# State-space mixer with an MLP chain: exponents that read their clamp value from PSUM, token scalars read in place, one transpose bank, and a new hand-written order

## The diff under test

- `exponents` uses an instruction with two tensor inputs (`scalar_tensor_tensor`): row minus token scalar, then the larger of it and a second tensor, the first column of a PSUM bank `floor`, repeated along the row. The bank is filled with -80 once.
- The token scalar is read from `tokpar` in place. `stok`, its copy and the wait for it are gone.
- `floor` takes a PSUM bank, so `pt` has one bank in place of two: `tokens` waits for the copy of the block just before.
- The four lists on POOL, PE, ACT and DVE are in another order. On ACT, `silu_z(c,3)` comes between `decays(c,0,1)` and `decays(c,1,0)`, `silu_x(c,3)` after `decays(c,2,1)`, and both `decays` of block 3 in the next step. `w_hi` is for tile c+1 where it was for c+2.

```diff
--- before.py
+++ after.py
@@ -548,7 +548,6 @@
         ps = lambda name: ctx.enter_context(nc.psum_tensor("mix_" + name, [P, BLK], F32))
         sem = lambda name: ctx.enter_context(nc.semaphore("mix_" + name))
         dcol = sb("dcol", [P, 2, 1])
-        stok = sb("stok", [P, 2, TILES, HPT])
 
         oraw = sb("oraw", [P, 2, DM + 1])
         osc = sb("osc", [P, 2, DM])
@@ -559,7 +558,9 @@
         sqacc = sb("sqacc", [P, TOK])
         onesq = sb("onesq", [P, 2])
         pa = [ps(f"pa{i}") for i in range(2)]
-        pt = [ps(f"pt{i}") for i in range(2)]
+        pt = ps("pt")
+
+        floor = ps("floor")
         py = [ps(f"py{i}") for i in range(2)]
         po = [ps(f"po{i}") for i in range(2)]
 
@@ -568,10 +569,10 @@
         px_done, pz_done, conv0_done, tap1_done, tap2_done, conv_done, x_done, z_done = stages
         w_hi_done = sem("w_hi_done")
         w_split = sem("w_split")
-        stok_done = sem("stok_done")
         o_scaled = sem("o_scaled")
         xtok_done = sem("xtok_done")
         xtok_copied = sem("xtok_copied")
+        floor_set = sem("floor_set")
         arg_done = sem("arg_done")
         dec_done = sem("dec_done")
         g_done = sem("g_done")
@@ -667,19 +668,19 @@
                                    ALU.add).then_inc(sq_added, 1)
 
             def step(c):
+                times_g(c, 0, 0)
+                times_g(c, 0, 1)
                 add_square(c - 1, 1)
                 times_g(c, 1, 0)
                 times_g(c, 1, 1)
+                add_square(c - 1, 2)
                 times_g(c, 2, 0)
-                add_square(c - 1, 2)
                 times_g(c, 2, 1)
                 add_square(c - 1, 3)
+                w_lo(c + 2)
                 times_g(c, 3, 0)
-                w_lo(c + 2)
+                add_square(c, 0)
                 times_g(c, 3, 1)
-                times_g(c + 1, 0, 0)
-                times_g(c + 1, 0, 1)
-                add_square(c, 0)
 
             steps(step)
 
@@ -716,9 +717,9 @@
 
                 n = NB * t.c + b
                 pe.wait_ge(x_done, n + 1)
-                wait_past(pe, xtok_copied, n - 1)
+                wait_past(pe, xtok_copied, n)
                 for k in range(b * TPB, (b + 1) * TPB):
-                    last = pe.transpose(pt[b % 2][:, k % TPB * P:(k % TPB + 1) * P],
+                    last = pe.transpose(pt[:, k % TPB * P:(k % TPB + 1) * P],
                                         xt[:, t.par, k * P:(k + 1) * P], ident[:])
                 last.then_inc(xtok_done, 1)
 
@@ -760,36 +761,36 @@
                 last.then_inc(o_done, 1)
 
             def step(c):
-                project_x(c, 1)
+                tokens(c - 1, 1)
+                outputs(c - 1, 0, 0)
                 output_rows(c - 1, 0)
                 outputs(c - 1, 0, 1)
+                project_x(c, 1)
+                project_x(c, 2)
                 output_rows(c - 1, 1)
-                project_x(c, 2)
-                tokens(c - 1, 2)
                 outputs(c - 1, 1, 0)
                 outputs(c - 1, 1, 1)
+                tokens(c - 1, 2)
+                project_x(c, 3)
                 tokens(c - 1, 3)
                 output_rows(c - 1, 2)
-                project_x(c, 3)
+                output_rows(c - 1, 3)
                 outputs(c - 1, 2, 0)
-                output_rows(c - 1, 3)
+                outputs(c - 1, 2, 1)
                 project_z(c, 0)
-                outputs(c - 1, 2, 1)
                 project_z(c, 1)
                 project_z(c, 2)
+                outputs(c - 1, 3, 0)
+                tokens(c, 0)
+                outputs(c - 1, 3, 1)
+                project_x(c + 1, 0)
                 project_z(c, 3)
-                outputs(c - 1, 3, 0)
-                outputs(c - 1, 3, 1)
-                tokens(c, 0)
-                project_x(c + 1, 0)
-                tokens(c, 1)
-                outputs(c, 0, 0)
 
             steps(step)
 
             pe.wait_ge(sq_added, NB * NCT)
             for t in range(TILES):
-                last = pe.matmul(pt[0][:, t:t + 1], sqacc[:, t * P:(t + 1) * P], onesq[:, 0:1],
+                last = pe.matmul(pt[:, t:t + 1], sqacc[:, t * P:(t + 1) * P], onesq[:, 0:1],
                                  start=True, stop=True)
             last.then_inc(ms_done, 1)
 
@@ -859,7 +860,7 @@
                 n = NB * t.c + b
                 act.wait_ge(xtok_done, n + 1)
                 wait_past(act, y_done, SPB * (n - 1))
-                act.copy(xtok[:, b % 2].rearrange("p t c -> p (t c)"), pt[b % 2][:]
+                act.copy(xtok[:, b % 2].rearrange("p t c -> p (t c)"), pt[:]
                          ).then_inc(xtok_copied, 1)
 
             def scale_o(c):
@@ -873,35 +874,35 @@
                                    scale=oraw[:, e, DM:DM + 1]).then_inc(o_scaled, 1)
 
             def step(c):
+                conv0(c, 3)
+                decays(c - 1, 3, 0)
+                square(c - 1, 0)
+                w_hi(c + 1)
+                decays(c - 1, 3, 1)
+                silu_x(c, 1)
+                copy_tokens(c - 1, 3)
                 silu_z(c, 0)
-                silu_x(c, 1)
                 silu_x(c, 2)
                 scale_o(c - 1)
                 silu_z(c, 1)
                 silu_z(c, 2)
+                decays(c, 0, 0)
+                square(c - 1, 1)
+                copy_tokens(c, 0)
+                conv0(c + 1, 0)
+                decays(c, 0, 1)
+                silu_z(c, 3)
+                copy_tokens(c, 1)
+                decays(c, 1, 0)
+                conv0(c + 1, 1)
+                decays(c, 1, 1)
+                decays(c, 2, 0)
+                conv0(c + 1, 2)
+                decays(c, 2, 1)
+                square(c - 1, 2)
                 silu_x(c, 3)
-                square(c - 1, 0)
-                silu_z(c, 3)
-                decays(c, 0, 0)
-                decays(c, 0, 1)
-                w_hi(c + 2)
-                copy_tokens(c, 0)
-                decays(c, 1, 0)
-                decays(c, 1, 1)
-                square(c - 1, 1)
-                conv0(c + 1, 0)
-                conv0(c + 1, 1)
-                decays(c, 2, 0)
-                copy_tokens(c, 1)
-                conv0(c + 1, 2)
                 copy_tokens(c, 2)
-                decays(c, 2, 1)
-                decays(c, 3, 0)
-                square(c - 1, 2)
-                copy_tokens(c, 3)
                 square(c - 1, 3)
-                conv0(c + 1, 3)
-                decays(c, 3, 1)
                 silu_x(c + 1, 0)
 
             steps(step)
@@ -918,10 +919,8 @@
                 conv_tap(dve, xt[:, t.par, cols(b)], pa[b % 2][:],
                          conv[:, t.par, TAPS - 1 - k:TAPS - k], k).then_inc(done, 1)
 
-            def s_by_tokens(t):
-                wait_past(dve, arg_done, SPB * NB * (t.c - 1))
-                dve.tensor_copy(stok[:, t.par], tokpar[:, :, bass.ds(HPT * t.c, HPT)]
-                                ).then_inc(stok_done, 1)
+            dve.memset(floor[:], -CAP).then_inc(floor_set, 1)
+            dve.wait_ge(floor_set, 1)
 
             def exponents(c, b, s):
                 if not 0 <= c < NCT:
@@ -930,9 +929,6 @@
 
                 m = SPB * (NB * t.c + b) + s
                 half, i0 = b // 2, b % 2 * BLK + s * SEQ
-                if b == 0 and s == 0:
-                    s_by_tokens(t)
-                    dve.wait_ge(stok_done, t.c + 1)
                 if b % 2 == 0 and s == 0:
                     dve.wait_ge(srow_in[half], 16 * HPT * (t.c + 1))
                 wait_past(dve, y_done, m - 2 * SPB + 1)
@@ -940,9 +936,10 @@
                     for j, i, k in ((0, slice(i0, i0 + SEQ), slice(0, SEQ)),
                                     (1, slice(i0 + P, i0 + SEQ), slice(SEQ, LW))):
                         tile = b * TPB + 2 * s + j
-                        last = dve.tensor_scalar(dec[:, b % 2, s, h, k], srow[:, half, h, i],
-                                                 stok[:, t.par, tile, h:h + 1], -CAP,
-                                                 ALU.subtract, ALU.max)
+                        last = dve.scalar_tensor_tensor(
+                            dec[:, b % 2, s, h, k], srow[:, half, h, i],
+                            tokpar[:, tile, HPT * c + h:HPT * c + h + 1],
+                            floor[:, 0:1].broadcast_to([P, k.stop - k.start]), ALU.subtract, ALU.max)
                 last.then_inc(arg_done, 1)
 
             def add_dx(c, b):
@@ -984,43 +981,43 @@
                 dve.tensor_tensor(rows, po[i][:], rows, ALU.add).then_inc(o_added, 1)
 
             def step(c):
-                add_rows(c - 1, 2)
+                add_dx(c - 1, 0)
+                exponents(c - 1, 3, 0)
+                tap(c, 2, 1)
+                gate(c - 1, 0)
+                add_rows(c - 1, 1)
+                add_dx(c - 1, 1)
+                exponents(c - 1, 3, 1)
                 tap(c, 2, 2)
                 tap(c, 3, 1)
                 tap(c, 2, 3)
                 tap(c, 3, 2)
```

(26 more changed lines are left out.)

## The kernel as it stood

| | us |
|---|---|
| median of 3 runs | 1621.53 |
| lowest and highest run | 1615.85, 1621.72 |
| the profiled execution, own time | 1617.42 |
| its span, first to last instruction | 1615.4 |
| PE busy | 1496.2 |
| DVE busy | 1199.4 |
| ACT busy | 1019.4 |
| POOL busy | 938.8 |

### One profiled run, no edit

How to read it: one execution, slowest core, us unless ns; L and a number is a source line. 1 busy time by engine, 2 the same in 40 slices (tenths; PEclk the granted TensorE clock), 3 DMA queues, 4 the chain that set the end, 5 groups by cost and what they waited for, 6 DMA issues and landing times. The chain is left out here.

```text
span 1615.4 us, 25959 instructions
## 1 busy us (share of the span) xinstructions
PE 1496.2 (93%) x8920; PEld 1200.1 (74%) x8920; DVE 1199.4 (74%) x2565; ACT 1019.4 (63%) x1620; POOL 938.8 (58%) x619
## 2 busy tenths in 40 slices
PE   6678999999999999999999998999999999999998
PEld 4556667666667666676666666789998998999988
DVE  7878788788788787887887887356676677677752
ACT  6557767767767677677676775366555555555542
POOL 4256677667766776776677667563535263343560
PEclk9889999999999999999999999899999999999999
DMA  4322223223232222222332311220100101020011
GB/s 134 105 85 99 66 86 99 66 85 99 70 103 76 92 86 72 92 86 73 97 93 70 108 65 53 71 74 1 63 1 27 36 0 62 0 75 0 0 53 40
DMA packets 50152, 107.52 MB, mean 67 GB/s; under 512 B 13249, under 2 KB 25793, under 8 KB 48449
## 3 DMA queue, kind: packets, MB, share of 16 engines
q1 hardware_dynamic: 50048, 106.21, 20.6%
HBM read 101.47 MB, written 4.72 MB: 66 GB/s over the span
## 5 line engine op out<-in xcount | busy, mean ns | idle before, releaser
L657 POOL TENSOR_TENSOR mix_dec<-mix_dec,gmat 128x768 f32<-128x768 f32 x256 | 466.6, 1836 | 222.4 <-ACT mix_dec L844 222.4
L517 DVE SCALAR_TENSOR_TENSOR xt<-mix_pa,conv,xt 128x510 f32<-128x510 f32 x372 | 263.9, 735 | 140.5 <-ACT xt L817 139.3
L1365 DVE TENSOR_TENSOR mlp_hlo<-mlp_h,mlp_hhi 128x512 fp32r<-128x512 f32 x192 | 208.2, 1086 | 184.8 <-ACT mlp_hhi L1297 184.6
L844 ACT ACTIVATE mix_dec<-mix_dec 128x768 f32<-128x768 f32 x256 | 209.6, 842 | 188.8 <-DVE mix_dec L943 188.3
L943 DVE TENSOR_SCALAR mix_dec<-srow,mix_stok 128x256 f32<-128x256 f32 (+1 forms) x1024 | 260.8, 327 | 27.0 <-PE mix_py L740 23.1
L740 PE MATMUL mix_py<-mix_dec,mix_xtok 128*64 128x256 f32 (+1 forms) x2048 | 213.3, 340 | 68.6 <-POOL mix_dec L657 36.9
L1292 ACT ACTIVATE mlp_h<-mlp_p,mlp_b1c 128x512 f32<-128x512 f32 x192 | 132.0, 687 | 203.7 <-PE mlp_p L501 197.8
L740 PEld LDWEIGHTS mix_py<-mix_dec,mix_xtok 128*64 128x64 f32 x2048 | 130.4, 138 | 166.8 <-ACT mix_xtok L862 81.9
L758 PE MATMUL mix_po<-mix_osc,mix_yg 128*128 128x256 f32 x1024 | 250.0, 389 | 0.0
L501 PE MATMUL mix_pa<-xhi,whi 128*128 128x512 f32 x496 | 220.7, 445 | 16.2 <-DVE xt L517 16.2
L1258 PE MATMUL mlp_p<-mlp_w2hi,mlp_hhi 128*128 128x256 f32 x768 | 218.7, 285 | 3.2 <-DVE acc L1424 3.2
(11 more groups left out here) (122 smaller groups left out, 2534.2 us busy)
## 6 DMA issues: line engine op xcount, KB each, us to landing
srow<-cs_rows SPq DMA_DIRECT2D x128, 512.0 KB, 4.6
wraw<-w_xz SPq DMA_DIRECT2D x32, 256.0 KB, 5.2
w1raw<-w SPq DMA_DIRECT2D x6, 1028.0 KB, 5.0
mlp_w2raw<-w SPq DMA_DIRECT2D x6, 1024.0 KB, 6.9
mix_oraw<-w_out SPq DMA_DIRECT2D x16, 257.0 KB, 2.7
prep_hid<-hidden SPq DMA_DIRECT2D x4, 512.0 KB, 5.6
xn_rows<-prep_hid SPq DMA_DIRECT2D x4, 512.0 KB, 2.9
mlp_res<-xn_rows SPq DMA_DIRECT2D x1, 2048.0 KB, 10.2
```

The lines of the kernel that those rows point to most:

```text
L517: return dve.scalar_tensor_tensor(d[:, :, k:SEQ], s[:, :, 0:SEQ - k], weight, d[:, :, k:SEQ], ALU.mult, ALU.add)
L657: pool.tensor_tensor(d, d, g, ALU.mult).then_inc(g_done, 1)
L844: act.activation(d, d, ACT.Exp, scale=-1.0).then_inc(dec_done, 1)
L1365: dve.tensor_tensor(hlo[:, j, :], h[:, j % 4, :], hhi[:, j, :].bitcast(F32), ALU.subtract).then_inc(hlo_done, 1)
```

## Forecast, written ahead of the run

Waits going round between engines set the 29.55 us step. PE's need of 26.9 plus 0.4 us of waits gives 27.3, saving 2.25 us 30 times, 67 us: 1617.4 - 67 = 1550 us, forecast's own range 1530 to 1576, overall 1527 to 1600.

## On the chip

Faster: a run takes 4.4% less time than it did.

The changed kernel takes **1547.8 us** (median of 4 runs, 1546.59 to 1549.2). The kernel before, run beside it, takes 1620.45 us: a ratio of 0.9557, interval 0.9535 to 0.9578. The profiled execution took 1548.06 us, with a span of 1546.0 us. The forecast was 1550.

The account below looks back on a forecast made before the run.

Parts of the forecast that it names:

- Part 1: Exponents on DVE in the new form: a unit of four instructions 1.29 us, +2.4 us a step (0 to +5.1).
- the 0.24 us: Share of two old exponent units' 2.17 us on DVE, possibly a wait for POOL, gone if the new form isn't held.
- Part 2: Token scalars read in place: DVE's copy and the wait behind it go, -0.9 us a step.
- Part 3: Order on ACT: four more table changes a step at 1.31 us each, ACT busy 26.6 us, under 1 us cover left.
- Part 4: One bank for token transposes: each block waits for the copy before, covered if ACT copies at once, else PE is late.
- Part 5: One step followed through the five engine lists: three links come close to PE, adding 0.4 us of waits.
- Link (b): DVE's chain in the walked step: tap(c,3,3) ends at 18.6 us, just when PE reaches project_z(c,1).
- I leave them equal: Start and end of the mixer stay bound by chains: no change, 5 us either way.
- (1): DVE becomes the bound: a unit 1.62 us, DVE needs 28.3 us, step 28.6 us, kernel 1589 us; chance 0.18.
- (2): PE waits 1.1 us for ACT's copy at each of four blocks: step 31.3 us, kernel 1670 us; chance 0.09.
- (3): A table change stops ACT for twice its load, 2.57 us: ACT needs 31.3 us, kernel 1670 us; chance 0.04.
- (4): Waits only move between engines: step within 0.25 us of 29.55, kernel 1610 to 1625 us; chance 0.07.

Follow-up runs that it names:

- Run 3: The kernel before, its order kept, with all other parts of the change (new exponents, scalars in place, one transpose bank): 1659.68 us, ratio 1.0262.
- Run 1: The changed kernel with the old form of the exponents (one tensor input, clamp as an immediate): 1847.09 us, ratio 1.1417.
- Run 4: The kernel before with only the token scalars read in place and their copy left out: 1615.85 us, ratio 1.0003.
- run 6: The changed kernel with a one-column unused Silu between two decays, so two table changes more per step: 1667.85 us, ratio 1.031.
- run 5: The kernel before with only one transpose bank in place of two: 1637.59 us, ratio 1.011.
- the tuned kernel: The changed kernel with three moves in the order, two on ACT's list and one on POOL's: 1534.86 us, ratio 0.9484.
- runs 7 and 8: The changed kernel with one, then two unused 512-column DVE instructions more per step, ahead of the taps before project_z(c,1): 1555.94 and 1577.85 us.

## Review

### Why the prediction was right, point by point

The forecast was that the order takes waits off PE at the price of busier DVE and ACT, 1550 us. The time came out at 1547.8, by that cause. That it came so near is in part luck: the step is 0.4 us longer than the sum had it, 11 us in all, and the start and the end gave 12 us that it had put at nothing.

- **What bounds the kernel: right.** Waits that went round, not a full engine. Run 3 shows that there is no gain without the order: all the rest alone loses 2.6%.
- **Part 1: the price right, the meaning missed.** The unit was put at 1.29 us from the spacing of the taps, and takes 1.30: by starts 0.39 us behind 256 columns and 0.26 behind 128. DVE came to 26.27 us a step instead of 25.7. Most of this is that I took off the old units with the tail of each row (7.9 us); by starts they cost less, two of them 1.83 us (504.91, with the next instruction at 506.74). But the sentence "alone, parts 1 and 2 make DVE slower; they can't be the gain" left the new form looking like a cost. Run 1 shows that the order can't stand without it: with the old form 1847 us. The trace of before had a sign of this, the 0.24 us that I put down as a wait that "would go", and the copy's wait for POOL; I did not ask what the same wait would be once the exponents stand beside POOL's products.
- **Part 2: right in the sum, wrong alone.** The copy went, and its 0.9 us. Run 4 shows that by itself the edit gives nothing: the wait for POOL is then the exponents'. Only the form that POOL doesn't hold makes it a saving.
- **Part 3: right.** A change cost 1.31 us as the row said (the Silus of 513.52 end at 514.66, the decay begins at 515.97); ACT was put at 26.6 us and shows 26.52 and 25.80 in two steps. The drain of 1380 ns, which the Trainium skill puts behind a load ("ScalarE: Activation LUTs", section "What ACT_TABLE_LOAD costs"), is not seen here: 0.01 us. "A further loss on ACT would show one to one" holds by run 6, at the place of its changes and with the clock granted in full.
- **Part 4: right.** The one bank made PE wait for a copy, but shortly: 0.34 us by starts at the place shown. In the old order the same bank costs 19.5 us (run 5).
- **Part 5 and the sum: the waits right, PE's need mis-sized.** I added 0.4 us of waits to a need of 26.9. In the tuned kernel, where PE hardly waits, a step is 27.26 us; against its 27.65 to 27.68 the changed kernel has the 0.4 us of waits. So the term "PE needs 26.8 to 27.45 us, and take 26.9" was short by 0.3 us at most, 10 us over 30 steps. Why is not shown: the need was read from the order of before, and in the new one other matmuls follow each other. Link (b) was near, as the walk had it: 0.5 us of cover (runs 7 and 8), where it gave none.
- **"I leave them equal": wrong by 12 us the other way.** The start gave 8.9 us, and the end 3.0 us. Some 2 us at the start are the first scalar copy (1.84 us) and part of the first exponents' 7.00 us, by runs 3 and 5; the rest comes only with the new order.
- **Rivals.** (1) DVE did not become the bound, but its price of 1589 us was too kind. It took DVE's need with 0.3 us of waits for the period. With a unit of 1.62 us DVE would be 2.6 us busier; by runs 7 and 8 all over 0.5 us of this would lengthen the step, if it lay at that place, to about 29.8 us, an estimate of some 1610 us: hardly any gain left. (2) The copies: PE waited 0.2 us for one, 0.34 by starts, not 1.1; in run 6, with ACT 2.8 us later, this rival's mechanism is what was seen, at 1668 us. (3) is refuted by the row behind each load. (4) is refuted by the step of 27.7 us.

### What to carry to other kernels

Before an instruction of DVE is moved, look at its longest duration, not its median: one that is held by POOL is cheap only in POOL's gaps, and a dearer form that is never held can be what lets an order work at all. Where each of two edits loses alone, build all four combinations before one is dropped. An engine's idle time in a step is not its cover: add a known instruction at the place in question and see how much of it the step takes up.

### What the hardware showed that I had not expected

- The two halves of the change interact by more than the change itself is worth: 294 us between a clamp value in SBUF and one in PSUM, with all else alike. Exponents that are held take up to 2094 ns each, and in a row of four a new product of POOL holds the next one.
- PE's granted clock fell to 0.50 behind single waits of 3.1 us in an otherwise busy step, though not behind all of them, and cost 2.4 us on sixteen matmuls. So a wait of 3.1 us cost 5.5 us there.
